# Chunk inverse of a gated delta rule by two 16x16 substitutions and matmuls for the lower left block

**Profile.** How to read it: one execution, slowest core, us unless ns; L and a number is a source line. 1 busy time by engine, 2 the same in 40 slices (tenths; PEclk the granted TensorE clock), 3 DMA queues, 4 the chain that set the end, 5 groups by cost and what they waited for, 6 DMA issues and landing times. The chain is left out here.

```text
span 7272.2 us, 195759 instructions
## 1 busy us (share of the span) xinstructions
PE 4621.0 (64%) x78513; PEld 3991.4 (55%) x78513; DVE 5425.6 (75%) x10088; ACT 3286.5 (45%) x5497; POOL 2786.6 (38%) x1789
## 2 busy tenths in 40 slices
PE   1666666666666666666666666666666666664994
PEld 1555555556555555555655555655565555563662
DVE  4888888888888888888888888888888888883003
ACT  1445454445444455444544445454454444541220
POOL 3444343344433434434434344343443434433003
PEclk6778877778777787777877778778787777886997
DMA  2000000000000000000000000000000000002223
GB/s 85 2 5 5 5 5 5 5 5 5 2 5 5 5 5 5 5 5 5 5 2 5 5 5 5 5 5 5 5 5 2 5 5 5 5 25 93 69 69 101
DMA packets 77478, 109.70 MB, mean 15 GB/s; under 512 B 20576, under 2 KB 66208, under 8 KB 75424
## 3 DMA queue, kind: packets, MB, share of 16 engines
q1 hardware_dynamic: 67616, 71.42, 3.1%
q0 software_dynamic: 8960, 25.39, 1.2%
HBM read 57.89 MB, written 38.89 MB: 13 GB/s over the span
## 5 line engine op out<-in xcount | busy, mean ns | idle before, releaser
L1561 POOL TENSOR_TENSOR state<-state,gc_end 128x512 f32<-128x512 f32 x512 | 594.7, 1173 | 1647.8 <-PE bank L595 1607.4
L589 PE MATMUL bank<-rhs,te 128*64 128x64 f32 x8192 | 432.2, 262 | 1054.3 <-DVE rhs L1266 725.5
L589 PEld LDWEIGHTS bank<-rhs,te 128*64 128x64 f32 x8192 | 360.4, 170 | 1141.1 <-DVE rhs L1266 1092.4
L572 PEld LDWEIGHTS bank<-state,ke 128*64 128x64 f32 x16384 | 610.5, 159 | 385.9 <-issue 194.6
L572 PE MATMUL bank<-state,ke 128*64 128x64 f32 x16384 | 649.7, 247 | 265.1 <-DVE outT L1284 171.7
L608 PE MATMUL last_two<-dvs,kte 128*64 128x64 f32 x16384 | 699.7, 250 | 179.3 <-DVE dvs L1273 179.3
L766 ACT ACTIVATE te<-tt 32x256 f32<-32x256 f32 x1024 | 421.9, 412 | 815.6 <-DVE tt L1250 805.1
L608 PEld LDWEIGHTS last_two<-dvs,kte 128*64 128x64 f32 x16384 | 637.7, 163 | 195.5 <-DVE dvs L1273 186.4
L1247 DVE TENSOR_TENSOR last_two<-last_two,prod 128x31 f32<-128x31 f32 (+15 forms) x1984 | 692.8, 349 | 68.1
L808 ACT ACTIVATE ke<-kq 32x512 f32<-32x512 f32 x1024 | 642.8, 628 | 198.6 <-DVE kq L1197 184.9
L1245 DVE TENSOR_TENSOR prod<-bd,last_two 128x31 f32<-128x31 f32 (+15 forms) x1984 | 670.6, 338 | 69.9
(11 more groups left out here) (254 smaller groups left out, 10392.7 us busy)
## 6 DMA issues: line engine op xcount, KB each, us to landing
w_sb<-in_L_ffn_W_dram SPq DMA_DIRECT2D x16, 1024.0 KB, 9.4
expert_rows<-ke SPq DMA_DIRECT2D x1, 8192.0 KB, 21.9
xrows<-expert_rows SPq DMA_DIRECT2D x16, 512.0 KB, 8.4
expert_outputs<-yrow POOLq DMA_DIRECT2D x16, 512.0 KB, 3.4
xt<-_attn_hidden_states_dram SPq DMA_DIRECT2D x32, 128.0 KB, 2.1
xr<-_attn_hidden_states_dram SPq DMA_DIRECT2D x32, 128.0 KB, 2.1
x_after_attention<-xr SPq DMA_DIRECT2D x32, 128.0 KB, 1.7
xo<-x_after_attention SPq DMA_DIRECT2D x32, 128.0 KB, 3.6
```

The lines of the kernel that those rows point to most:

```text
L572: mm = pe.matmul(bank_mem[g][s, q % 4 * DK:q % 4 * DK + DK], ke[:, c, r, q, s], state[:, hh * HQ + q, r, :], start=(r == 0), stop=(r == 1))
L589: pe.matmul(bank_mem[g][s, q % 4 * DK:q % 4 * DK + DK], te[:, q, s], rhs[:, q, :], start=True, stop=True)
L1561: pool.tensor_tensor(sv, sv, gc_end[:, vh, 4 * g:4 * g + 4, c].unsqueeze(2).broadcast_to([P, 4, 2 * DK]), ALU.mult).then_inc(sem(f"state_f ...
```

**Starting point.**

- median of 3 runs: 7274.76 us (7270.02 to 7275.66)
- profiled execution, its own time: 7273.93 us
- its span: 7272.2 us
- granted TensorE clock, mean: 0.793
- TensorE busy: 4621.0 us, 64%
- VectorE busy: 5425.6 us, 75%
- ScalarE busy: 3286.5 us, 45%
- GpSimd busy: 2786.6 us, 38%

**Computes.**

```python
def step(S, inp):
    q_t, k_t, v_t, b_g, b_beta = inp
    S = S * jnp.exp(b_g)[..., None, None]
    kv = jnp.einsum('mbhk,mbhkv->mbhv', k_t, S)
    dv = (v_t[None] - kv) * b_beta[..., None]
    S = S + k_t[..., :, None] * dv[..., None, :]
    o_t = jnp.einsum('mbhk,mbhkv->mbhv', q_t, S)
    return (S, o_t)
...
angles = pos[:, None, None, None] * omega_scale[None, :, :, None] * inv_freq
...
qr = _l2norm(_rotary(q, cos, sin)) * scale
kr = _l2norm(_rotary(k, cos, sin))
```

**Modification.**

- The 32x32 inverse is made of its two 16x16 diagonal blocks, which 15 joint steps of VectorE invert, and the lower left block, which is minus the product of the second inverse, the block of the system and the first inverse.
- TensorE forms that product in two rounds of 128 small matmuls (`cut_products`, `lower_left`), each round in two groups: chunk 0, and chunks 1 to 3. ScalarE takes the first round from PSUM, VectorE the second (`finish_inverse`). New columns of the constants select the upper or the lower 16 rows of each 32.
- TensorE's memory read of chunk 0 is issued between the two groups of the first round, at the end of the half before; the rows for the queries, and VectorE's `queries_for_memories`, move from the chunk systems to the end of the solve.
- GpSimd computes the high part of the turns first and the low part last. VectorE adds the low part before the first corrections, between the two finishing operations.
- `sum_decays` moves from the middle of the solve to its end, and `weigh_decays` into the next half.
- In the last stage four loads of the residual become one.

```diff
+        cut = sb("cut", [P, NC, HQ, C])
...
-        low, low2 = (kq[:].rearrange("p r q s t -> p (r q s t)")[:, i * HQ * P:(i + 1) * HQ * P].rearrange("p (q t) -> p q t", q=HQ)
-                     for i in range(2))
+        low, low2 = sin_t[:], dec[:].rearrange("p q c i -> p q (c i)")
+        whole_turns = raw[:].rearrange("p s h t -> p (s h t)").rearrange("p (q t) -> p q t", q=HQ)
         at = cos_t[:].rearrange("p q t -> p (q t)").rearrange("p (c q i) -> p c q i", c=NC, q=HQ)
-        a_prob = bd[:].rearrange("p q c i -> p (q c) i")
+        bd_flat = bd[:].rearrange("p q c i -> p (q c i)")
+        a_prob = bd_flat.rearrange("p (i b j) -> p b i j", b=2, j=C)
+        a_blocks = bd_flat.rearrange("p (i x j) -> p i x j", x=4, j=HC)[:, :, 0:4:3, :]
+        tt_blocks = bd_flat[:, 0:HC * C].rearrange("p (c q i) -> p c q i", c=NC, q=HQ)
+        t_blocks = bd_flat[:, HC * C:2 * HC * C].rearrange("p (c q j) -> p c q j", c=NC, q=HQ)
         t_flat = last_two[:].rearrange("p b x -> p (b x)")
-        t_prob = t_flat.rearrange("p (i j) -> p i j", i=C)
-        t_diagonal = t_flat[:, 0:C * C:C + 1]
+        t_prob = t_flat[:, 0:HC * C].rearrange("p (i b j) -> p i b j", b=2, j=HC)
+        t_diagonal = t_flat[:, 0:HC * (C + 1)].rearrange("p (i x) -> p i x", x=C + 1)[:, :, 0:C].rearrange("p i (b j) -> p b i j", b=2)[:, :, :, 0]
+        bank_cut = (banks[7], banks[6])
...
+            MODES = tuple(slice(32 * m, 32 * m + 32) for m in range(4))
+
+            GROUPS = (range(0, 1), range(1, NC))
+
+            def cut_products(u, g):
+
+                pe.wait_ge(sem("t_turned"), u + 1)
+                pe.sem_inc(sem("pe_held"), 1)
+                for c in GROUPS[g]:
+                    for q in range(HQ):
+                        x = (c * HQ + q) * HC
+                        for s in MODES:
+                            top = slice(s.start, s.start + HC)
+                            mm = pe.matmul(bank_cut[g][s, x:x + HC], at[top, c, q, :], t_blocks[top, c, q, :], start=True, stop=True)
+                mm.then_inc(sem("cut_full"), 1)
+
+            def lower_left(u):
+
+                for g in range(2):
+                    pe.wait_ge(sem("cut_ready"), 2 * u + g + 1)
+                    pe.sem_inc(sem("pe_held"), 1)
+                    for c in GROUPS[g]:
+                        for q in range(HQ):
+                            x = (c * HQ + q) * HC
+                            for s in MODES:
+                                mm = pe.matmul(bank_cut[g][s, x:x + HC], cut[s, c, q, :], tt_blocks[s, c, q, :], start=True, stop=True)
+                    mm.then_inc(sem("low_full"), 1)
...
-                if hh == 1:
-                    pe.wait_ge(sem("logits_taken"), since("logits_taken", n))
-                if not first:
-                    memory_read(v, vh, 0)
+                if not first:
+                    lower_left(v)
...
                 gram(u, 0)
-                rows(4 + hh)
                 if not first:
                     update_and_outputs(v, 3)
...
+                rows(4 + hh)
+                cut_products(u, 0)
+                if hh == 0 and not first:
+                    pe.wait_ge(sem("logits_taken"), since("logits_taken", n))
+                memory_read(u, hh, 0)
+                cut_products(u, 1)
...
-                    act.wait_ge(sem("state_ready1"), since("state_ready1", 4 * v + 4))
-                for b in range(2):
-                    act.activation(last_two[:, b], zero[:].broadcast_to([P, 512]), ACT.Copy).then_inc(sem("inverse_cleared"), 1)
+                    act.wait_ge(sem("state_ready0"), since("state_ready0", 4 * v + 4))
+                act.activation(last_two[:, 0], zero[:].broadcast_to([P, 512]), ACT.Copy).then_inc(sem("inverse_cleared"), 1)
+
+            def take_cut(u):
+
+                act.wait_ge(sem("t_turned"), u + 1)
+                for g, of in enumerate((slice(0, 1), slice(1, NC))):
+                    act.activation(tt[:, of, :, 0:HC], tt_blocks[:, of], ACT.Copy, scale=upper)
+                    act.wait_ge(sem("cut_full"), 2 * u + g + 1)
+                    act.activation(cut[:, of, :, 0:HC], bank_cut[g][:, :].rearrange("p (c q j) -> p c q j", c=NC, q=HQ)[:, of], ACT.Copy, scale=minus_lower
+                                   ).then_inc(sem("cut_ready"), 1)
...
                 act.wait_ge(sem("kt_ready"), u + 1)
                 expand_kte(u, 0)
-                act.wait_ge(sem("tt_ready"), u + 1)
+                take_cut(u)
+                act.wait_ge(sem("tt_ready"), 2 * u + 1)
                 expand_te(u, 0)
...
             def turns_mod_1(u):
 
-                dve.wait_ge(sem("turns_summed"), u + 1)
-                ln(dve.tensor_scalar(cos_t[:], tm[3], ROUND0, -ROUND0, ALU.add, ALU.add))
-                ln(dve.tensor_tensor(tm[3], tm[3], cos_t[:], ALU.subtract))
+                dve.wait_ge(sem("high_summed"), u + 1)
+                ln(dve.tensor_scalar(whole_turns, tm[3], ROUND0, -ROUND0, ALU.add, ALU.add))
+                ln(dve.tensor_tensor(tm[3], tm[3], whole_turns, ALU.subtract))
 
             def add_low_turns(u):
+                dve.wait_ge(sem("low_summed"), u + 1)
...
                     s4 = slice(4 * b4, 4 * b4 + 4)
-                    free(dve.tensor_tensor(bd[:, s4].rearrange("p q c i -> p (q c i)"), b[:, :],
-                                           dec[:, s4].rearrange("p q c i -> p (q c i)"), ALU.mult))
+                    bv = b[:].rearrange("p (x i) -> p x i", i=C)
+                    bd_rows, dec_rows = (a[:, s4].rearrange("p q c i -> p (q c) i") for a in (bd, dec))
+                    ln(dve.tensor_tensor(bd_rows[:, :, 0:HC], bv[:, :, 0:HC], dec_rows[:, :, 0:HC], ALU.mult))
+                    free(dve.scalar_tensor_tensor(bd_rows[:, :, HC:C], bv[:, :, HC:C], upper, dec_rows[:, :, HC:C], ALU.max, ALU.mult))
...
             def solve(u, hh, first, meanwhile={}):
 
-                ln(dve.transpose(a_prob, at.rearrange("p c q i -> p i (c q)")))
-                dve.wait_ge(sem("inverse_cleared"), 2 * u + 2)
-                ln(dve.transpose(t_diagonal.rearrange("p (c q) -> p c q", c=NC), col[:, :, 1, hh * HQ:hh * HQ + HQ]))
-                for j in range(C - 1):
+                ln(dve.transpose(a_prob, at.rearrange("p c q (b i) -> p b i (c q)", b=2)))
+                dve.wait_ge(sem("inverse_cleared"), u + 1)
+                ln(dve.transpose(t_diagonal.rearrange("p b (a i) -> p b a i", a=2),
+                                 col[:, :, 1, hh * HQ:hh * HQ + HQ].rearrange("p (b a) q -> p b a q", b=2)))
+                for j in range(HC - 1):
                     for do in meanwhile.get(j, ()):
                         do()
-                    rows, cols = C - 1 - j, j + 1
-                    pr = prod[:, 0:rows * cols].rearrange("p (i c) -> p i c", c=cols)
-                    below = t_prob[:, j + 1:C, 0:cols]
-                    ln(dve.tensor_tensor(pr, a_prob[:, j + 1:C, j:j + 1].broadcast_to([P, rows, cols]),
-                                         t_prob[:, j:j + 1, 0:cols].broadcast_to([P, rows, cols]), ALU.mult))
+                    rows, cols = HC - 1 - j, j + 1
+                    pr = prod[:, 0:rows * 2 * cols].rearrange("p (i b c) -> p i b c", b=2, c=cols)
+                    below = t_prob[:, j + 1:HC, :, 0:cols]
+                    ln(dve.tensor_tensor(pr, a_blocks[:, j + 1:HC, :, j:j + 1].broadcast_to([P, rows, 2, cols]),
+                                         t_prob[:, j:j + 1, :, 0:cols].broadcast_to([P, rows, 2, cols]), ALU.mult))
                     ln(dve.tensor_tensor(below, below, pr, ALU.subtract))
                 if not first:
                     dve.wait_ge(sem("te_ready"), 4 * u)
-                vec(dve.transpose(tt[:].rearrange("p c q i -> p i (c q)"), t_prob), "tt_ready", u + 1)
+                t_rows = t_prob.rearrange("p i b j -> p i (b j)")
+                ln(dve.transpose(tt_blocks.rearrange("p c q i -> p i (c q)"), t_rows))
+                vec(dve.transpose(t_blocks.rearrange("p c q j -> p j (c q)"), t_prob.rearrange("p i b j -> p j b i")), "t_turned", u + 1)
+
+            def finish_inverse(v, g):
+
+                of = slice(0, 1) if g == 0 else slice(1, NC)
+                dve.wait_ge(sem("low_full"), 2 * v + g + 1)
+                vec(dve.scalar_tensor_tensor(tt[:, of, :, HC:C], tt_blocks[:, of], lower,
+                                             bank_cut[g][:, :].rearrange("p (c q i) -> p c q i", c=NC, q=HQ)[:, of], ALU.mult, ALU.add), "tt_ready", 2 * v + g + 1)
...
                 memories(right_sides, 0)
                 turns_mod_1(u)
+                if not first:
+                    if hh == 0:
+                        weigh_decays(n)
+                    finish_inverse(v, 0)
+                add_low_turns(u)
+                if not first:
+                    finish_inverse(v, 1)
                 memories(decayed_corrections, 0)
-                add_low_turns(u)
...
                 chunk_systems(u, 0)
```

(56 more changed lines are left out.)

**Outcome.** The edit saved 3.4% of the run time.

The kernel takes 7028.6 us, the median of 4 runs (7022.93 to 7036.42), against 7273.83 us for the kernel before, run beside it. The ratio is 0.9664, with a 95% interval of 0.965 to 0.9679: 245 us, or 3.4%, less. The forecast was 6,815 us; the gain is about half of the 460 us that the sum promised, and the time lies above the range that was given (6,640 to 7,000 us).

The account below looks back on a forecast made before the run. VectorE was taken to bound the kernel where the change acts. Per half 15.1 - 8.5 + 5.2 - 1.1 = 10.7 us, less some 3.5 for waits, leaves 7.2, or 460 us in 64 halves: 6,815 us, range 6,640 to 7,000.

Parts of the forecast that it names:

- the 460 us that the sum promised: Whole kernel: 7.2 us less per half, over 64 halves, was to save 460 us.
- The substitution gets 15.1 us shorter per half: VectorE's solve: 15 joint steps, estimated at 8.7 us, replace 31 steps of 23.80 us, 15.1 us less.
- The added vector work is 1.1 us: VectorE after the substitution: two finishing operations and the split masked multiplication add an estimated 1.1 us per half.
- The new chain of 336 small matmuls: TensorE, solve's end to first correction: some 14 us plus 1 to 2 us handovers; 9 us becomes about 17 to 18.
- The moved queries and low turns take 5.2 us off the path: Query products and low turn parts now run while TensorE works, taking 5.2 us per half off the path elsewhere.
- ScalarE and waits further on take 3.5 us back: Per half, ScalarE's expansions ahead of its new copies, and waits for GpSimd and gram products, take some 3.5 us.
- The clock is the uncertainty: TensorE's chain: staying at half clock costs 4.5 us more per half, leaving a gain of 2.7 us.
- Slower if the 16-column matmuls don't overlap and take 110 ns each: TensorE's chain: the 256 then last 28 us and the kernel ends at about 7,600 us; chance of slower 0.04.

**Why the prediction was wrong.**

It had the direction right and the size twice too large. The main cause of the small gain is that the new chain of small matmuls makes TensorE wait for its own instructions. TensorE's pauses for "issue" rose from 21 us to 335 us in a stretch of 5000 us, 13 us for each tile of 128 tokens. Each burst of 128 small matmuls and their weight loads is 256 instructions, the content of one packet of 16,384 bytes of the instruction queue, and the 133 longer pauses in that stretch end 1.42 us (median) after such a packet has arrived. With the loop's jump of TensorE moved away from this chain, and not one matmul changed, the kernel took 6854.54 us instead of 7028.6; with three quarters of the small matmuls left out, though TensorE was busy almost as long (4940.5 us instead of 4997.1), it took 6655.97 us.

A tile has two halves. TensorE's loop jumps back inside the chain of one of them, called the half at the jump here; the other has no jump. Times without a start are means over the tiles between 1000 and 6000 us.

- **The substitution gets 15.1 us shorter per half.** Right: 14.8 us (23.80 to 9.01) in the half at the jump and 15.5 us in the other, from which the operations of `sum_decays` and `weigh_decays` were moved out as well; 15.1 on average. The new two-block operations cost 195 ns at 30 elements and 286 ns at 126.
- **The added vector work is 1.1 us.** Right in size: the two half-size transposes take 2.1 us together against 1.89 for the old one, the finishing operations 0.35 and 0.61 us. But most of it lies between the substitution and the first correction, and is part of the growth below.
- **The new chain of 336 small matmuls takes some 14 us with 1 to 2 us of handovers, so the time from the substitution to the first correction grows by about 8.5 us, from 9 to 17 or 18.** This is the step that failed. It grew by 15.8 us (9.16 to 24.97) in the half at the jump and by 13.7 us (5.95 to 19.69) in the other, 14.8 on average. Three things in it were wrong.
  - The count. The 336 are 64 + 16 matmuls as the trace counts them and 256 products as the program counts them. The trace has two matmuls for each product, so the chain has 592. The prices, 29 ns and 52 ns, had been read from stretches of the trace that count its matmuls (140 in 4.00 us, 60 in 3.15 us): with the right count they give 17 to 31 us.
  - The price. A small matmul is cheaper in the array than these (128 in 1.90 us at a granted clock near 0.50, 15 ns each), but after each 256 instructions TensorE stood for about 1.9 us, so the pace is one burst in 3.74 us, 29 ns for a matmul with its weight load, and the loop's jump added a pause of 4.61 us in the middle of the chain. In the half at the jump the chain took 21.9 us, 11.6 us of work and 10.3 us of pauses; in the other it took 15.6 us. That the second fits the forecast's 14 to 16 us is luck: two errors, half the count and too high a price, cancel there.
  - The start. It was 9 us before only in the half that was read; in the other it was 5.95 us, 7.6 on average.
- **The moved queries and low turns take 5.2 us off the path, and ScalarE and waits further on take 3.5 us back.** The 3.5 was a guess with no measured number behind it. From the first correction to the next substitution it is 3.4 us less per half, so at most 1.8 us came back.
- **The clock is the uncertainty.** The low clock was there: 0.50 in the half without a jump, from 0.9 us after the chain's start, and from 3520 us on in the half at the jump, where it had been 0.89 and 0.96 in the 4 us before. But with three idle matmuls that held it at 1.00 for the first round of products, the kernel gained only 45 us and TensorE still paused 4.54 us; those matmuls themselves may have hidden up to 60 us of what the clock gives, so its price is not settled. The choice between full and half clock left out the pauses, in which TensorE does nothing at either.
- **Slower if the 16-column matmuls don't overlap and take 110 ns each.** They overlap: 256 were busy for 4.09 us where 64 on one tile of the array were busy for 3.56 us. The price itself was good: 3.56 us for 64 matmuls, 32 products, is 111 ns a product.

With the measured terms the sum closes: 15.1 - 14.8 + 3.4 = 3.7 us a half, against 3.8 us measured (245 / 64). So the forecast's mechanism, VectorE's gain partly given back on TensorE, was right, and the term of the chain was too small by 6.3 us a half; the too large guess for the waits further on hid some of that. What remains open is how much of the pauses could be avoided altogether: moving the jump took away 174 us, and thinning the instructions 373 us, and the two were not tried together.

**What to carry to other kernels.**

Count the instructions of a chain as well as its work, and count them as the trace does: here one product of the program was two matmuls and two weight loads. When work moves from one vector operation to hundreds of tiny matmuls, price each matmul at the longer of its time in the array and its share of the instruction supply (29 ns with its weight load here, against 10 to 15 ns of array time; 64 that took 56 ns each, one after another, ran without such a pause), and look in the profile before for pauses named "issue". Put a loop's jump where its engine waits for another engine anyway; the place of the jump can be chosen for each engine by itself.

**What the runs showed of the hardware.**

- Packets of the instruction queue were 16.4 KB, and TensorE's bursts between two pauses 127 to 129 matmuls with their weight loads, also with one column for sixteen (128 in 1.88 us, against 1.90). A burst started 1.42 us (median of 133) after such a packet had arrived.
- A loop's jump cost TensorE a pause of 4.6 us where work was ready, with two instruction packets in it; VectorE paused 3.37 us at the place of its own jump (3.19 us in the kernel before). The first was removed by moving the jump to where the engine had 4.6 us to wait; VectorE's was not moved.
- Four 32x32 tiles of the array worked side by side: 256 matmuls in 4.09 us, 64 on one tile in 3.56 us, both at low clock.
- The Trainium skill, "TensorEngine Tiling (Array Packing)", section "Instruction Overhead", says that a matmul of one column takes as long as one of 60. The trace comes near to it: a mean of 187 ns with 1 column and 209 ns with 16.
